# Full 512-column layer-1 matmuls behind every other group, and dense features in free rows of z, in a pairwise-interaction tower

**Profile.** How to read it: one execution, slowest core, us unless ns; L and a number is a source line. 1 busy time by engine, 2 the same in 40 slices (tenths; PEclk the granted TensorE clock), 3 DMA queues, 4 the chain that set the end, 5 groups by cost and what they waited for, 6 DMA issues and landing times.

```text
span 203.8 us, 2970 instructions
## 1 busy us (share of the span) xinstructions
PE 176.9 (87%) x1216; PEld 58.2 (29%) x1216; DVE 142.4 (70%) x136; ACT 28.1 (14%) x39; POOL 116.0 (57%) x120
## 2 busy tenths in 40 slices
PE   0093987899889898889988999999999989999895
PEld 0030432233222121123322332423434323232440
DVE  0073899899499979978992989897866565754500
ACT  0057140200101110020001100111002111111413
POOL 3777877778777777777777777777122202204000
PEclk9999999999999999999999999999999999999999
DMA  5999995101000000000000000001000000000000
GB/s 185 377 376 363 349 404 142 16 13 18 13 13 15 13 16 13 16 13 13 13 13 16 14 15 13 16 13 13 3 2 0 0 0 3 0 0 0 3 0 0
DMA packets 7519, 12.75 MB, mean 63 GB/s; under 512 B 2929, under 2 KB 5681, under 8 KB 6994
## 3 DMA queue, kind: packets, MB, share of 16 engines
q1 hardware_dynamic: 3266, 9.01, 12.1%
q0 software_dynamic: 3456, 1.78, 5.3%
q10 hardware_dynamic: 784, 1.78, 2.5%
HBM read 12.56 MB, written 0.00 MB: 62 GB/s over the span
## 4 chain that ended last, share of the span: by engine, by line
PE 45%; POOL 38%; issue 12%; DMA 2%; ACT 1%
POOL rows_sb L310 38%; PE u_ps L550 16%; PE z_ps L564 13%; PE spare_ps L584 10%; PE u_ps L613 3%; PE u_ps L607 2%; DMA rows_sb<-in_tbl,ids_sb 1%; DMA ids_sb<-in_ids 1%; PE spare_ps L620 1%; PE u_ps L532 1%; ACT z_sb L383 1%; ACT y_sb L420 0%
## 5 line engine op out<-in xcount | busy, mean ns | idle before, releaser
L455 DVE TENSOR_TENSOR product_sb<-u_ps,e_sb 128x1024 f32<-128x1024 f32 x95 | 112.0, 1218 | 30.9 <-PE u_ps L550 30.9
L310 POOL DMA_INDIRECT rows_sb<-in_tbl,ids_sb x108 | 105.6, 978 | 35.4 <-issue 32.6
L550 PE MATMUL u_ps<-e_sb,w_sb 32*128 32x512 f32 (+2 forms) x380 | 65.1, 637 | 6.0 <-DVE product_sb L455 3.7
L564 PE MATMUL z_ps<-product_sb,summing_sb 128*32 128x512 f32 x380 | 50.9, 604 | 0.0
L322 POOL TENSOR_TENSOR partial_sb<-stage_sb,partial_sb 128x512 f32<-128x512 f32 x8 | 10.2, 1270 | 37.0 <-ACT stage_sb L368 37.0
L550 PEld LDWEIGHTS u_ps<-e_sb,w_sb 32*128 32x128 f32 (+2 forms) x380 | 19.0, 183 | 32.7 <-DVE product_sb L455 18.9
L584 PE MATMUL spare_ps<-z_sb,w_sb 128*128 128x256 f32 x80 | 25.5, 419 | 0.8 <-ACT z_sb L383 0.8
L441 DVE TENSOR_SCALAR one_hot_sb<-half_ids_sb,row_marks_sb 128x2048 bf16<-128x2048 f16 x26 | 18.3, 752 | 4.3 <-ACT half_ids_sb L362 3.4
L584 PEld LDWEIGHTS spare_ps<-z_sb,w_sb 128*128 128x128 f32 x80 | 12.6, 188 | 27.2 <-issue 23.4
L564 PEld LDWEIGHTS z_ps<-product_sb,summing_sb 128*32 128x32 f32 x380 | 7.6, 107 | 35.8 <-DVE product_sb L455 23.5
L496 PE MATMUL u_ps<-dense_sb,w_dense_sb 16*128 16x512 f32 x8 | 7.2, 1076 | 9.8 <-DMA b_sb<-in_b 9.8
(11 more groups left out here) (25 smaller groups left out, 45.7 us busy)
## 6 DMA issues: line engine op xcount, KB each, us to landing
rows_sb<-in_tbl,ids_sb POOLq DMA_INDIRECT x108, 2.3
w_sb<-in_w SPq DMA_DIRECT2D x1, 1536.0 KB, 6.8
w_sb<-in_short_ids SPq DMA_DIRECT2D x1, 1024.0 KB, 5.6
z_sb<-in_short_ids SPq DMA_DIRECT2D x1, 1024.0 KB, 8.1
table_sb<-in_set ACTq DMA_DIRECT2D x2, 512.0 KB, 10.0
product_sb<-in_short_ids SPq DMA_DIRECT2D x1, 1024.0 KB, 13.4
table_sb<-in_set ACTq DMA_DIRECT2D x1, 640.0 KB, 11.2
w_sb<-in_w_slabs SPq DMA_DIRECT2D x1, 640.0 KB, 11.5
```

Source lines behind the costliest of these rows:

```text
L310: pool.indirect_dma_start(rows_sb[:, g, t, q, :], None, tables[k], bass.IndirectOffsetOnAxis(ap=ids_sb[:, t, k:k + 1], axis=0),).then_inc( ...
L455: dve.tensor_tensor(product_sb[:, k % PRODUCT_SLOTS], u_ps[:, ENTRY["unit", k] % RING], factor, ALU.mult).then_inc(multiplied, 1)
L550: last = nc.tensor.matmul(u_ps[:, ENTRY["unit", k] % RING, half, :], w_sb[row:row + rows, slab, :], e_sb[row:row + rows, n, :], start=True ...
L564: last = nc.tensor.matmul(z_ps[DIM * group:DIM * (group + 1), :], summing_sb[:, DIM - row:2 * DIM - row], product_sb[:, (t // 2) % PRODUCT ...
```

**Starting point.**

- time, median of 3: 207.68 us (205.83 to 207.96)
- profiled execution, its own time: 206.15 us
- its span: 203.8 us
- granted TensorE clock: 1.00
- TensorE busy: 176.9 us (87%)
- VectorE busy: 142.4 us (70%)
- GpSimd busy: 116.0 us (57%)
- ScalarE busy: 28.1 us (14%)

**Task.**

```python
e = jnp.stack([tbl_0[ids[:, 0]], ..., tbl_38[ids[:, 38]]], axis=1)   # 512 x 39 x 32
p, q = e[:, ROW, :], e[:, COL, :]                                     # 741 pairs
z = jnp.einsum('bpc,apc,bpa->bp', p, w, q)                            # 512 x 741
h = jnp.concatenate([z, dense_ctx], axis=1)                           # 512 x 757
h = jnp.maximum(h @ W_top1 + b_top1, 0.0)                             # 757 x 512
h = jnp.maximum(h @ W_top2 + b_top2, 0.0)                             # 512 x 256
y = h @ W_top3
```

**Modification.**

- Layer-1 matmuls of chunks 0 to 4 have all 512 columns and are planned behind every second group, from an earlier group on; each chunk's four are evicted by themselves. The chunk-0 results go to `partial_sb` with the bias by ScalarE, the other sixteen through twelve staging slots (in the space of the lookup tables) to adds on GpSimd. VectorE's four adds are gone.
- The dense features' own matmuls, their four evictions and their weights are gone. Sixteen rows of z that no tile fills, in chunks 0 and 5, take the dense features by four placing matmuls each, and layer 1 reads them with the rest of the chunk.
- In the last block, ScalarE copies each of the three features to rows 96 to 127 of another buffer, and the fourth tile of each group reads the copy. The tile with the block's inner pairs moves from the last group to the first.
- Some loads at the start come in another order, and ScalarE's function table is loaded ahead.

```diff
@@ plan_tiles
-        if n < LAST_BLOCK:
-            for first, inside in ((0, {1: 0, 2: 0, 3: 1}), (2, {0: 3, 1: 2, 3: 2})):
-                block.append((n, n, DIM * first, 2 * DIM, slabs, {s: (at + s, at + q) for s, q in inside.items()}))
+        if n < LAST_BLOCK:
+            block = crossing + inner
         else:
-            inside = {0: 2, 1: 0, 2: 1}
-            block.append((n, n, 0, LANES, slabs, {s: (at + s, at + q) for s, q in inside.items()}))
+            late = [t if k % QUAD < QUAD - 1 else t[:2] + (DIM * LAST_ITEMS, DIM, True) + t[5:]
+                    for k, t in enumerate(crossing[:-LAST_ITEMS])]
+            block = crossing[-LAST_ITEMS:] + inner + late
@@ plan_fills
-FILL_PARTS = [(6, 0, 1, (0, 1)), (8, 1, 2, (2, 3)), (9, 0, 1, (4,))]
-HALVES = 2
+FILL_FROM = [(4, 2), (5, 5), (7, 1), (8, 2), (9, 1)]
+HALVES = 1
+FILL_EVERY = 2
 def plan_fills():
     fills = {}
-    for part, (n, k, each, chunks) in enumerate(FILL_PARTS):
-        waiting = [("fill", part, m, c, half) for m in range(M1) for c in chunks for half in range(HALVES)]
-        while waiting:
-            taken = fills.setdefault((n, k), [])
-            taken += waiting[:each]
-            del waiting[:each]
-            k += 1
-            if k == len(GROUPS[n]) and n < LAST_BLOCK:
-                n, k = n + 1, 0
+    for c, (n, k) in enumerate(FILL_FROM):
+        for m in range(M1):
+            for half in range(HALVES):
+                fills.setdefault((n, k), []).append(("fill", m, c, half))
+                for _ in range(FILL_EVERY):
+                    if (n, k) != (LAST_BLOCK, len(GROUPS[LAST_BLOCK]) - 1):
+                        n, k = (n, k + 1) if k + 1 < len(GROUPS[n]) else (n + 1, 0)
     return fills
@@ gpsimd
             pool.wait_ge(partials_kept, M1)
...
+            for k in range(PARTS - M1):
+                m = k % M1
+                pool.wait_ge(parts_staged, k + 1)
+                if k >= M1:
+                    pool.wait_ge(parts_added, k - M1 + 1)
+                pool.tensor_tensor(partial_sb[:, m, :], stage(k), partial_sb[:, m, :], ALU.add).then_inc(parts_added, 1)
@@ scalar
+            def keep_part(m, c):
+                act.wait_ge(partials_made, M1 * c + m + 1)
+                if c == 0:
+                    act.wait_ge(tail_loaded, TAIL_LOADS)
+                    act.activation(partial_sb[:, m, :], spare_ps[:], ACT.Identity,
+                                   bias=b1_sb[:, m:m + 1]).then_inc(partials_kept, 1)
+                    return
+                k = M1 * (c - 1) + m
+                if k >= STAGE_SLOTS:
+                    act.wait_ge(parts_added, k - STAGE_SLOTS + 1)
+                act.activation(stage(k), spare_ps[:], ACT.Copy).then_inc(parts_staged, 1)
+            def copy_last(q):
+                act.wait_ge(blocks_kept, BLOCKS)
+                act.activation(copies_sb[DIM * LAST_ITEMS:LANES, q, :], e_sb[DIM * q:DIM * (q + 1), LAST_BLOCK, :],
+                               ACT.Copy).then_inc(copies_kept, 1)
+            act.dma_start(table_words(table_sb, 0), set_tables[0]).then_inc(tables_loaded[0], 16)
+            act.dma_start(row_marks_sb[:], row_marks).then_inc(marks_loaded, 16)
             act.dma_start(dense_sb[:], dense_t).then_inc(dense_loaded, 16)
...
-            for m in range(M1):
-                act.wait_ge(dense_made, m + 1)
-                act.activation(partial_sb[:, m, :], dense_ps[m], ACT.Identity,
-                               bias=b1_sb[:, m:m + 1]).then_inc(dense_kept, 1)
+            act.preload_act_table(ACT.Relu)
             for s in range(2):
                 halve_ids(s)
@@ vector
-            def keep_partial(m):
-                dve.wait_ge(partials_made, m + 1)
-                dve.tensor_tensor(partial_sb[:, m, :], spare_ps[:], partial_sb[:, m, :],
-                                  ALU.add).then_inc(partials_kept, 1)
@@ tensor
-            def place_dense():
+            def place_dense(c):
                 pe.wait_ge(dense_loaded, DENSE_LOADS)
-                for m in range(M1):
-                    nc.tensor.matmul(dense_ps[m], w1_dense_sb[:, LANES * m:LANES * (m + 1)], dense_sb[:],
-                                     start=True, stop=True).then_inc(dense_made, 1)
+                if c:
+                    pe.wait_ge(z_kept, c)
+                for group in range(QUAD):
+                    nc.tensor.matmul(z_ps[DIM * group:DIM * (group + 1), :],
+                                     placing_sb[:, DENSE_CHUNKS.index(c), DIM * group:DIM * (group + 1)], dense_sb[:],
+                                     start=True, stop=False, tile_position=(0, DIM * group))
@@ contract
-                        m, n, row, rows, slab, _ = TILES[2 * k + half]
+                        m, n, row, rows, copied, slab, pairs = TILES[2 * k + half]
+                        moving = e_sb[row:row + rows, n, :]
+                        if copied:
+                            q = pairs[0][1] - QUAD * n
+                            pe.wait_ge(copies_kept, q + 1)
+                            moving = copies_sb[row:row + rows, q, :]
                         last = nc.tensor.matmul(
                             u_ps[:, ENTRY["unit", k] % RING, half, :], w_sb[row:row + rows, slab, :],
-                            e_sb[row:row + rows, n, :], start=True, stop=True, tile_position=(row, 0))
+                            moving, start=True, stop=True, tile_position=(row, 0))
@@ add_up
-                    if row == 0 and group == 0 and chunk:
+                    if row == 0 and group == 0 and chunk in DENSE_CHUNKS[1:]:
+                        place_dense(chunk)
+                    elif row == 0 and group == 0 and chunk:
                         pe.wait_ge(z_kept, chunk)
@@ fill
-                        pe.wait_ge(partials_kept, done)
-                    else:
-                        pe.wait_ge(parts_staged, done - M1)
+                elif half == 0 and k <= M1:
+                    pe.wait_ge(partials_kept, k)
+                elif half == 0:
+                    pe.wait_ge(parts_staged, k - M1)
```

More of the change, by code:

```diff
@@ L51, in plan_tiles @@
         count = items_of(n)
-        block = []
+        at = QUAD * n
+        crossing, inner = [], []
         for m in range(n):
             for q in range(count):
[L55 to L58, removed]
+                pairs = {s: (QUAD * m + s, at + q) for s in range(QUAD)}
+                crossing.append((m, n, DIM * q, DIM, False, slabs + m, pairs))
+        inside = [(0, {1: 0, 2: 0, 3: 1}), (2, {0: 3, 1: 2, 3: 2})] if n < LAST_BLOCK else [(0, {0: 2, 1: 0, 2: 1})]
+        for first, slots in inside:
+            rows = LANES // len(inside)
+            inner.append((n, n, DIM * first, rows, False, slabs + n, {s: (at + s, at + q) for s, q in slots.items()}))
         if n < LAST_BLOCK:
-            for first, inside in ((0, {1: 0, 2: 0, 3: 1}), (2, {0: 3, 1: 2, 3: 2})):
-                block.append((n, n, DIM * first, 2 * DIM, slabs, {s: (at + s, at + q) for s, q in inside.items()}))
-        else:
-            inside = {0: 2, 1: 0, 2: 1}
-            block.append((n, n, 0, LANES, slabs, {s: (at + s, at + q) for s, q in inside.items()}))
-        slabs += 1
+            block = crossing + inner
+        else:
+            late = [t if k % QUAD < QUAD - 1 else t[:2] + (DIM * LAST_ITEMS, DIM, True) + t[5:]
+                    for k, t in enumerate(crossing[:-LAST_ITEMS])]
+            block = crossing[-LAST_ITEMS:] + inner + late
+        slabs += n + 1
         units = [len(tiles) // 2 + k for k in range(len(block) // 2)]
@@ L81 @@
 PRODUCT_SLOTS = 6
-assert N_TILES == 2 * UNITS and {tuple(sorted(p)) for t in TILES for p in t[5].values()} == {
+assert N_TILES == 2 * UNITS and {tuple(sorted(p)) for t in TILES for p in t[6].values()} == {
     (i, j) for j in range(ITEMS) for i in range(j)}
@@ L88, in z_place, with dense_places @@
     return r // CHUNK_ROUNDS, t % QUAD, QUAD * (r % CHUNK_ROUNDS)
-FILL_PARTS = [(6, 0, 1, (0, 1)), (8, 1, 2, (2, 3)), (9, 0, 1, (4,))]
-HALVES = 2
+DENSE_CHUNKS = (0, Z_CHUNKS - 1)
+def dense_places():
+    used = {(z_place(t)[0], DIM * z_place(t)[1] + z_place(t)[2] + s) for t, tile in enumerate(TILES) for s in tile[6]}
+    free = {c: [row for row in range(LANES) if (c, row) not in used] for c in DENSE_CHUNKS}
+    first = [(DENSE_CHUNKS[0], row) for row in free[DENSE_CHUNKS[0]]][:DENSE // 2]
+    return first + [(DENSE_CHUNKS[1], row) for row in free[DENSE_CHUNKS[1]]][:DENSE - len(first)]
+DENSE_PLACES = dense_places()
+assert len(DENSE_PLACES) == DENSE
+FILL_FROM = [(4, 2), (5, 5), (7, 1), (8, 2), (9, 1)]
+assert len(FILL_FROM) == Z_CHUNKS - 1
+HALVES = 1
+FILL_EVERY = 2
 def plan_fills():
     fills = {}
-    for part, (n, k, each, chunks) in enumerate(FILL_PARTS):
-        waiting = [("fill", part, m, c, half) for m in range(M1) for c in chunks for half in range(HALVES)]
-        while waiting:
-            taken = fills.setdefault((n, k), [])
-            taken += waiting[:each]
```

(114 more changed lines are left out.)

**After the run.** Faster: a run takes 2.7% less time than it did.

The changed kernel takes 201.43 us (201.12 to 202.07, 4 runs) against 207.28 us for the kernel before in the same comparison: ratio 0.973, 95% interval 0.967 to 0.979. Where the clock of an execution is listed, the kernel before takes 205.7 to 206.6 us at a granted clock of 1.00 and 207.7 to 208.7 us at 0.992; its profiled execution (206.15 us) is one of the first kind, so the two traces differ by 4.65 us of time and 4.1 us of span (203.8 to 199.7), not by the 5.85 us of the medians.

A forecast was written before the change was run, and what follows sets the result against it. The prediction took GpSimd's gathers to bound the kernel up to 107.7 us and the groups behind that; block 8 -2.8, its last unit -0.2, block 7 +0.7 and block 9 -3.3 sum to -5.6, giving 202.0 us, between 199.0 and 205.4.

The forecast's parts named there:

- Total, -5.6 us to 202.0: Whole kernel: -2.8 - 0.2 + 0.7 - 3.3 = -5.6 us, giving 202.0 us; faster by over 1% had chance 0.87.
- Everything ahead of block 7's turn: Up to 107.7 us serial gathers on GpSimd set the time; removing or moving other work there gains nothing by itself.
- block 7's halves free: Block 7 in the kernel before: its 256-column layer-1 matmuls fit a 0.63 us TensorE wait, so cost nothing.
- A plain group: Behind block 7's turn: returns every 2.70 us, 1.07 contraction, 1.00 sums, 0.63 of TensorE waiting for VectorE.
- A full matmul at 0.86 us: 512-column layer-1 matmul behind a group: costs 0.86 us, making the group 2.93 us, 0.23 over one without.
- Block 8 -2.8: Block 8: three groups with a 512-column matmul and five without take 22.3 us in place of 25.0, so -2.8.
- block 7 +0.7: Block 7: gets three 512-column layer-1 matmuls where 256-column ones had cost nothing, adding 0.7 us.
- Block 9 -3.3: Block 9: five periods fall from 17.7 to 14.2 us, last contraction gives 0.85, dense placing adds 1.0; about -3.3.
- -0.2 for the matmul behind block 8's last unit: End of block 8: the layer-1 matmul behind its last unit saves 0.2 us.
- the dense placing: Block 9's last group: four added matmuls placing the dense features cost like one round of sums, +1.0 us on the path.
- the 5.0 of six contractions at 0.84: Block 9: copies in rows 96 to 127 cut contractions from 1.91 to 1.07 us; without overlap 5.0 us returns.
- The adverse case, 208.5 us: Copied tiles in block 9 don't overlap, returning 5.0 us, and moved lookups delay block 7's turn by 1.5 us: 208.5 us.

**Why the prediction was right, and what in it was wrong.**

The main cause of the 5.85 us is twofold, and a part was given back. In the last block the copies in rows 96 to 127 let the fourth tile of a group run beside the other three, so the contraction takes 1.07 to 1.14 us instead of 1.91; the block with its sums fell from 31.65 to 27.25 us. Undoing the copies alone makes that stretch 4.1 us longer and the kernel 2.6 us slower (201.4 to 204.0), or 4.5 us (197.8 to 202.3) in a kernel whose ids load first. The layer-1 matmuls moved ahead of block 7's turn, where TensorE waits for gathers, and out of block 8, which had two halves behind each group; blocks 7 and 8 fell from 48.9 to 46.1 us. Putting full matmuls back at the later places makes the way from block 7's turn to the end of the sums 3.7 us longer and the kernel 2.6 us slower, or 4.9 us in the kernel whose ids load first. Why each edit cost less than its chain in the one kernel isn't shown; in the other, what the profiled executions lose beyond the chain lies ahead of block 7's turn. Against this the new order of the loads cost 3.6 us: with ScalarE's loads, a table first, held back until the ids had landed, and nothing else changed, the kernel took 197.8 instead of 201.4 us. The full width of the matmuls gave nothing that can be seen, and the move of the dense features was not tested alone; its four placing matmuls in the last block cost 0.99 us on the path.

Point by point:

- **Total, -5.6 us to 202.0.** Measured 201.43, -5.85. That it came so close is luck: errors offset each other. From trace to trace the span fell by 4.1 us: -7.3 behind block 7's turn, +3.2 ahead of it. The rest is the kernel before, whose median holds executions at a clock of 0.992 that take some 2 us more than the profiled one. No trace here shows where in them the clock was low. The profiled one waits 1.74 us for gathers at block 7's turn and keeps its clock; an edit that waited 1.82 us at a turn lost 1.6 us to a lowered clock behind it. That the slower executions lose their time in this way fits, but isn't shown.
- **Everything ahead of block 7's turn "has only to stay ahead" of the gathers, and gains nothing.** Of TensorE's work ahead of the turn this is right: with all of it in place the turn followed the gathers, at 107.77 us once the ids came first, against 107.88 in the kernel before. But matmuls moved there are gone from behind the turn, and five full ones put back made that part 3.7 us longer; the forecast booked this under block 8 and called block 7's halves free. The step failed in taking the gathers themselves as untouched. They start when the ids land, and the reordered loads moved that from 2.18 to 4.56 us after the issue; block 7's turn came 3.2 us later. The Trainium skill, "DMA: Bandwidth & Descriptors", section "Issuing engines are not separate DMA queues", says that DMAs started by different engines run on the same 16 DMA engines and interleave. By that rule the ids share the engines with a table load issued at the same time from another queue; the traces agree, with 4.56 us beside the table load and 1.81 us without it.
- **A plain group (contraction and sums, no layer-1 matmul) at 2.70 us, with a gap of 0.63 that a half fills.** Wrong: the 0.63 us were the half. A plain group takes 2.48 us, bound by contraction, one product of VectorE and the hand-overs.
- **A full matmul at 0.86 us, its group at 2.93.** Wrong: between tiled matmuls it takes 1.06 and its group 3.19. The 0.86 was read where full matmuls follow each other; between tiled ones each visit of whole-array matmuls costs about 0.2 more (0.63 for 256 columns, 1.06 for 512, a difference of 0.43). A pair, one plain group and one with a full matmul, comes to 5.67 us against the 5.63 forecast, as the two errors cancel. The Trainium skill, "TensorEngine Tiling (Array Packing)", section "Key Properties", states that changing the tiling mode drains the engine. By that rule a visit has a cost whatever its columns; the traces agree with their 0.2 us. No run tells the drain from the visit's first weight load, which takes about as long (0.19 us). A full matmul is then no better than two halves in one place, 1.06 either way. Against a half behind every group it saves a visit but leaves VectorE to be waited for: with halves everywhere the kernel took 200.77 us, 0.7 less with overlapping runs.
- **Block 8 -2.8, block 7 +0.7.** Measured from turn to turn -2.40 and -0.45; -2.85 for both against -2.1.
- **Block 9 -3.3, and -0.2 for the matmul behind block 8's last unit.** Measured -4.40 for both. The contraction (1.07 to 1.14) and the dense placing (0.99) were as forecast. The copies alone are worth 4.1, not the 5.0 of six contractions at 0.84, because a plain group falls only from 2.90 to 2.48 and then waits for VectorE. Missing on the other side were the cheaper plain groups themselves and a wait of 0.6 us for ScalarE's copy of z ahead of a half behind the first group, which is gone from the chain.
- **The adverse case, 208.5 us.** Its first half, tiles that don't overlap, didn't come. Its second, a late turn of block 7, did, at twice the size and from another source: the ids and not the lookups.

**What to carry to other kernels.**

When a change reorders loads at the start, look first at what the longest serial chain begins with; here 54 KB of ids behind which 108 gathers queue were worth 3.6 us, more than half of the whole change. Before calling time between two instructions a gap, check in the chain whether it is the very instruction that is to be moved. A layer's matmuls that can run anywhere belong where TensorE waits for data. Where, as here, a stage bound by TensorE fills three of four row groups, a copy into the fourth can pay (4.1 us of the chain). And a wait of TensorE can be followed by a lowered clock, which then lengthens the work behind it (1.6 us behind a wait of 1.82 us).

**What the runs showed of the hardware.**

- Waits of TensorE can cost more than their length. In the kernel after it is idle for 2.50 us ahead of block 5's turn; the granted clock is 1.00 in the idle stretch and 0.68 in the 5.3 us behind it (0.56 between 72 and 75 us), and the eight sum instructions take 1.93 us instead of 1.06. Idle for 4.34 us, it had 0.50 in the next 4.8 us. Idle for 1.82 us in another run, it had 0.60 in the next 4.3 us. In the kernel before, 1.74 us of idle time left the clock at 1.00. With the ids first, TensorE didn't wait there and the clock stayed at 1.00.

TensorE's two rows in the kernel after, ahead of the wait and behind it:

```profile
67.64 1.06 PE L589 MATMUL z_ps<-product_sb,summing_sb 128*32 128x512 f32 x8
71.21 0.63 PE L552 MATMUL u_ps<-identity_sb,rows_sb 128*128 128x128 f32 x4 [2.50 <-DMA rows_sb<-in_tbl,ids_sb]
...
73.23 1.93 PE L589 MATMUL z_ps<-product_sb,summing_sb 128*32 128x512 f32 x8
```

- A change between the 32-row or 32-column matmuls and one over the whole array costs TensorE about 0.2 us a visit in f32: 0.63 and 1.06 us for 256 and 512 columns, where a matmul of 512 columns in a row of such takes 0.86 us (6.87 us for eight).
- In the profiled executions the first gather took 1.77 us in the kernel after, issued at 5.57 us, and 1.09 us in the kernel before, issued at 3.19 us. With the ids first it took 1.09 us again, issued at 2.82 us.
